# First cross attention of a decoder: each batch's key stack loaded in two halves of the key tiles, the first half issued in the middle of the batch that still uses the buffer

## The edit

The six key DMAs of a batch become two sets of six: keys 0 to 767 (tiles 0 to 5, 1536 bytes per row) and keys 768 to 1443 (tiles 6 to 11, 1352 bytes per row). For batch b + 2 the first set is issued as soon as batch b has issued the units of tiles 0 to 5; in SP's program it stands behind `load_kh` and ahead of `sp_mrow` of batch b + 1. The second set stays at the place of the old six. The two batches loaded ahead of the loop get both sets at once. PE waits for the sum of both.

```diff
--- before.py
+++ after.py
@@ -742,6 +742,7 @@
         assert MB.shape[1] == 128
         DH0 = 8.0 ** -0.5
         QDMA = 16 * 2 * len(TERMS)
+        KEYS = ((0, 128 * (KT // 2)), (128 * (KT // 2), S))
         UNITS = 4 * KT
         MAXU = 3 * TILES
 
@@ -880,7 +881,7 @@
 
             def body(b, u, more):
                 nxt, early = EARLY, 0
-                nc.tensor.wait_ge(kst_ld[u], loads_until(b, u, 96))
+                nc.tensor.wait_ge(kst_ld[u], loads_until(b, u, 192))
                 nc.tensor.wait_ge(va_ld[u], loads_until(b, u, 16))
                 nc.tensor.wait_ge(qs_ld, b * QDMA + QDMA)
                 nc.tensor.wait_ge(mrow_ld, b * 16 + 16)
@@ -1072,11 +1073,11 @@
                     nc.sync.dma_start(dst[r0:r0 + 8, 0:16 * L].rearrange("d (p s q) -> d p s q", p=8, s=2)[:, :, s, :],
                                       a["q_parts"][pq].rearrange("(p s d) n -> s d p n", s=2, d=8)[s][:, :, bass.ds(b * L, L)]).then_inc(done, 16)
 
-        def sp_keys(b, u):
+        def sp_keys(b, u, first, end):
 
             for t, (_, pk) in enumerate(TERMS):
-                nc.sync.dma_start(KST[u][16 * t:16 * t + 16, :, :],
-                                  a["k_parts"][bass.ds(b, 1), pk].rearrange("b (p i) n -> i (b p) n", i=16)).then_inc(kst_ld[u], 16)
+                nc.sync.dma_start(KST[u][16 * t:16 * t + 16, :, first:end],
+                                  a["k_parts"][bass.ds(b, 1), pk].rearrange("b (p i) n -> i (b p) n", i=16)[:, :, first:end]).then_inc(kst_ld[u], 16)
 
         def sp_values(b, u):
             nc.sync.dma_start(VFLAT[u], a["v_rows"][bass.ds(b, 1)].rearrange("b p n -> (b p) n")).then_inc(va_ld[u], 16)
@@ -1092,7 +1093,8 @@
             nc.sync.wait_ge(op_done, 2)
             nc.sync.wait_ge(kp_st, 16 * B)
             nc.sync.wait_ge(v_st, 16 * B)
-            sp_keys(0, 0)
+            for first, end in KEYS:
+                sp_keys(0, 0, first, end)
             sp_values(0, 0)
             nc.sync.wait_ge(one_row, 1)
             for u in range(2):
@@ -1104,7 +1106,8 @@
             nc.sync.wait_ge(qs_zero, 1)
             sp_queries(QS[0], qs_ld, 0)
             sp_mrow(0, 0, 1)
-            sp_keys(1, 1)
+            for first, end in KEYS:
+                sp_keys(1, 1, first, end)
             sp_values(1, 1)
             nc.sync.dma_start(packs["late"], a["pack_late"]).then_inc(ld["late"], 16)
             nc.sync.wait_ge(qs1_zero, 1)
@@ -1116,11 +1119,13 @@
                 if more == 2:
                     nc.sync.wait_ge(mx_mm, b * MAXU + MAXU)
                     load_kh(b + 2, u)
+                    nc.sync.wait_ge(unit_done, b * UNITS + 4 * (KT // 2))
+                    sp_keys(b + 2, u, *KEYS[0])
                 if more:
                     sp_mrow(b + 1, 1 - u, b * 2 + 2)
                 if more == 2:
                     nc.sync.wait_ge(unit_done, b * UNITS + UNITS)
-                    sp_keys(b + 2, u)
+                    sp_keys(b + 2, u, *KEYS[1])
                     nc.sync.wait_ge(acc_free, b + 2)
                     sp_values(b + 2, u)
             each_batch(body)
```

## The program it belongs to

```python
T = jnp.asarray(HEAD_DIM, Q.dtype) ** 0.5          # HEAD_DIM = 8, NUM_HEAD = 16
q = (Q @ Wq + bq) / T
k = K @ Wk + bk                                    # K = V = ctx_1024, 1444 rows per batch
v = V @ Wv + bv
q = q.reshape(b, -1, NUM_HEAD, HEAD_DIM)
k = k.reshape(b, -1, NUM_HEAD, HEAD_DIM)
v = v.reshape(b, -1, NUM_HEAD, HEAD_DIM)
scores = jnp.einsum('bqhd,bkhd->bhqk', q, k)
attn = jax.nn.softmax(scores, axis=-1)
out = jnp.einsum('bhqk,bkhd->bqhd', attn, v).reshape(b, -1, D_MODEL)
return out @ Wo + bo
```

## The kernel as it stood

| quantity | value |
|---|---|
| time, median of 3 runs | 1052.45 us (1051.73 to 1053.25) |
| profiled execution: its own time, its span | 1049.29 us, 1047.4 us |
| busy PE, DVE, ACT, POOL | 935.6, 693.0, 590.9, 412.1 us |
| granted TensorE clock, mean | 0.947 of full speed |
| SP's DMA queue (q1) | 41090 packets, 71.78 MB, 31.3% of the 16 DMA engines' span |
| loads from `k_parts` | 56 DMAs of 361.0 KB, median 10.8 us from issue to landing |
| loads from `v_rows` | 8 DMAs of 816.0 KB, median 20.7 us from issue to landing |

### One profiled run, no edit

How to read it: one execution, slowest core, us unless ns; L and a number is a source line. 1 busy time by engine, 2 the same in 40 slices (tenths; PEclk the granted TensorE clock), 3 DMA queues, 4 the chain that set the end, 5 groups by cost and what they waited for, 6 DMA issues and landing times.

```text
span 1047.4 us, 16359 instructions
## 1 busy us (share of the span) xinstructions
PE 935.6 (89%) x5516; PEld 557.2 (53%) x5558; DVE 693.0 (66%) x1083; ACT 590.9 (56%) x1165; POOL 412.1 (39%) x263
## 2 busy tenths in 40 slices
PE   6699989997789899899976988999999999998866
PEld 3345545553245444455543544777777777765444
DVE  3689888995967866687115544668668668753262
ACT  4467768773467666667935764443553453443254
POOL 3497666643101110110001110557767767665001
PEclk9879999997599999999999986899999999999899
DMA  2377677858589767697202001110100100100000
GB/s 68 111 251 258 215 256 233 307 186 153 106 171 138 89 107 113 108 130 88 47 30 67 2 1 57 57 29 29 57 28 28 56 28 0 29 1 0 1 1 16
DMA packets 47093, 95.65 MB, mean 91 GB/s; under 512 B 11233, under 2 KB 23425, under 8 KB 46898
## 3 DMA queue, kind: packets, MB, share of 16 engines
q1 hardware_dynamic: 41090, 71.78, 31.3%
q10 hardware_dynamic: 5936, 23.00, 6.1%
HBM read 78.01 MB, written 16.68 MB: 90 GB/s over the span
## 4 chain that ended last, share of the span: by engine, by line
PE 55%; DVE 6%; ACT 6%; issue 4%; SPq 2%; DMA 2%; POOL 2%; another core or an unknown queue 0%; POOLq 0%; ACTq 0%; DVEq 0%
PE ps L1460 10%; PE ps L1483 10%; PE ps L894 7%; PE ps L867 7%; PE ps L1427 4%; PE ps L836 4%; PE ps L927 3%; DVE arena L1012 2%; PE ps L1229 2%; SPq L1072 2%; ACT arena L1326 2%; PE ps L1440 1%; POOL arena L1572 1%; PE ps L1501 1%; DMA arena<-k_parts 1%
## 5 line engine op out<-in xcount | busy, mean ns | idle before, releaser
L1572 POOL TENSOR_TENSOR arena<-arena 128x800 f32<-128x800 f32 x96 | 185.1, 1928 | 113.1 <-ACT arena L1544 112.3
L953 ACT ACTIVATE arena<-ps 128x400 f32<-128x400 f32 (+1 forms) x384 | 168.1, 504 | 75.6 <-PE ps L894 72.8
L992 DVE TENSOR_REDUCE arena<-ps 128x1 f32<-128x512 f32 (+3 forms) x273 | 162.6, 653 | 55.0 <-remote 35.2
L1544 ACT ACTIVATE arena<-arena 128x400 f32<-128x400 f32 x192 | 101.2, 537 | 133.4 <-DVE arena L1606 133.1
L1606 DVE TENSOR_TENSOR arena<-ps,arena 128x400 f32<-128x400 f32 x192 | 106.5, 569 | 88.5 <-PE ps L1483 88.4
L1460 PE MATMUL ps<-arena 128*128 128x400 f32 (+1 forms) x384 | 150.6, 501 | 0.4 <-issue 0.4
L582 POOL TENSOR_TENSOR arena<-arena 128x800 f32<-128x800 f32 x63 | 118.6, 1899 | 44.0 <-DVE arena L690 26.8
L690 DVE TENSOR_TENSOR_SCAN arena<-ps,arena 128x400 f32<-128x400 f32 x128 | 119.6, 977 | 20.8 <-POOL arena L582 8.8
L894 PE MATMUL ps<-arena 97*128 97x200 bf16 (+1 forms) x768 | 118.0, 252 | 8.7 <-DMA arena<-k_parts 4.2
L836 PE MATMUL ps<-arena 128*128 128x512 bf16 (+3 forms) x278 | 110.5, 406 | 7.3 <-DVE arena L965 3.5
L313 PE MATMUL ps<-arena,weights_mamba 128*128 128x400 f32 x256 | 101.0, 518 | 0.0
(11 more groups left out here) (211 smaller groups left out, 1326.7 us busy)
## 6 DMA issues: line engine op xcount, KB each, us to landing
arena<-b_rows SPq DMA_DIRECT2D x64, 400.0 KB, 5.0
arena<-k_parts SPq DMA_DIRECT2D x56, 361.0 KB, 10.8
k_parts<-arena ACTq DMA_DIRECT2D x8, 1083.0 KB, 7.0
v_rows<-arena ACTq DMA_DIRECT2D x8, 816.0 KB, 10.8
arena<-v_rows SPq DMA_DIRECT2D x8, 816.0 KB, 20.7
ctxT<-ctx_t ACTq DMA_DIRECT2D x8, 722.0 KB, 9.4
ctxT<-ctx_t SPq DMA_DIRECT2D x8, 722.0 KB, 4.2
arena<-ctx SPq DMA_DIRECT2D x8, 704.0 KB
```

The source lines that it names most:

```text
L953: nc.scalar.activation(PT[kt % 2][0:n, g * HT:(g + 1) * HT], PS[0:n, QK_BANKS[g], 0:HT], ACT.Exp).then_inc(exp_done, 1)
L992: nc.vector.tensor_reduce(MX[0:m, t, c:c + 1], PS[0:m, max_bank(unit), 0:KC[c][1]], X_AXIS, ALU.max).then_inc(mx_read, 1)
L1572: nc.gpsimd.tensor_tensor(DS[0:n, :], PT5[kt % 2][0:n, :], (ZERO if kt == 0 else DS)[0:n, :], ALU.add).then_inc(ds5, 1)
```

## Expected

PE and the maxima on DVE were taken to bound a batch of about 31.4 us; +4.4 us at batch 1's start less 1.4 us of KH wait gave +3.0 us, so 1055.5 us, range 1051.5 to 1059.5.

## On the chip

Faster: a run takes 1.1% less time than it did.

The changed kernel takes 1042.88 us (median of 4; 1042.07 to 1047.03) where the kernel before takes 1052.09 us (median of 4; 1050.20 to 1053.25): a ratio of 0.989, 95% interval 0.9852 to 0.9927 (the quotient of the two medians, 0.991, lies inside it). It is faster, and the prediction was that it would be slower.

A forecast was written before the change was run, and what follows sets the result against it.

The forecast's parts named there:

- The place and kind of the loss: Start of batch 1: its maxima row lands behind the first half of batch 2's keys, 3.5 to 5 us late, say 4.4.
- only one wait of 1.4 us for KH could be won: From batch 1 on: KH lands sooner, which removes batch 1's 1.4 us wait; batch 0's 2.8 us stay.
- The steady batches: One batch, between sets of key DMAs (315.48 to 346.92 us): PE and the maxima on DVE bound it at about 31.4 us.
- halved rows move at the same rate: Key DMAs: 116 GB/s as before, 18.7 us in all, halves 10.0 and 8.7; a fifth slower would pass 1065 us.
- KH would land some 9 us sooner: From batch 1 on: less stands ahead of the queries and KH, so KH lands some 9 us sooner.
- No wait at later starts: Later batch starts: the half drains by 27 us into a batch, the row lands near 28, ahead of the end at 31.4.

## Looking back

### Why the prediction was wrong

The main cause of the measured outcome: in the kernel before, the six large key DMAs of a batch (361 KB each, 128 rows of 2888 bytes) occupied the 16 DMA engines for about 19 us at 118 GB/s, and two things came late by them: the load of the first key part (KH), which the maxima of a later batch need, and, as far as the traces tell, the blocks of PE's own program. Batches were up to 6 us longer than the 30.14 us that they take without these waits: from the maxima row of batch 1 to that of batch 6 it was 163.8 us, against 150.7 us in the changed kernel. Cutting the key DMAs into twelve, which the change did as a side effect, is enough to win this: cut alone and issued where the six had stood, the kernel took 1042.33 us, a ratio of 0.987 (0.983 to 0.992), as good as the change itself (0.989, and 0.992 with an interval of 0.989 to 0.996 when run again). Twelve DMAs with rows of full length gave 0.990 and twenty-four gave 0.977 (0.972 to 0.982), with not one stop or late load left. So the number of DMAs that the same bytes are cut into is what counts, not the row length.

Point by point:

- **The place and kind of the loss were right, its size too small.** It was said that the half of the keys issued in the middle of batch 0 would stand ahead of the row maxima of batch 1 (one small load) in a queue still full with the start-up loads, and that batch 1 would start about 4.4 us late. It started 7.1 us late. PE waited 3.0 us for the row, but KH, though issued ahead of the half, also landed later, and its wait grew from 2.8 to 5.2 us; each pause was followed by matmuls at the lower clock (0.50 from 312 to 314 us, 0.56 from 322 to 324 us). With the row issued ahead of the half, nothing else changed, the loop (from the first score matmul of batch 0 to the output projection) was 7.3 us shorter and the kernel took 1038.58 us, a ratio of 0.985.
- **That from batch 1 on only one wait of 1.4 us for KH could be won was the step that failed.** It took the two waits that the profile named as DMA (2.8 and 1.4 us) for all that DMA cost. 6.8 us more stood in the same list as "issue" and 1.9 us as a wait for ACT that was one for KH. From the row of batch 1 to that of batch 6 the change won 13.1 us, where 1.4 us were forecast. The "issue" time was PE standing still in the middle of a group of equal matmuls, in the longest case for 3.0 us after the eleventh of sixteen, while a 16 KB instruction packet was on DMA engines full of keys; that it was this packet that PE lacked is inferred. That these stops are owed to the key traffic was shown by taking each suspect away: with KH loaded first the waits for KH vanished and 7.9 us of stops stayed (1045.41 us); with about half of the key bytes left out as well, which also makes the DMAs smaller, the stops fell to 0.3 us (1036.61 us). The pauses cost clock as well: after the one of 3.0 us the granted clock was 0.50 for 2 us and more, and that batch took 6.0 us too long for 4.0 us of waits.
- **The steady batches were taken for bound by PE and DVE at 31.4 us.** That was one batch's length, 1.4 us of wait included. Without waits they take 30.14 us, and the batches before took 31 to 36. A row of batch lengths would have shown it: work that is the same in each batch and differs by 5 us is waiting for something.
- **That halved rows move at the same rate was wrong by 5%, to the good side.** The bytes of two halves, both issued at the old place, moved at 124 instead of 118 GB/s. (The 18.7 us for six DMAs were too low by 0.4 us at the stated 116 GB/s, as a KB in the profile is 1024 bytes.)
- **That KH would land some 9 us sooner was right.** It landed 15.4 to 16.4 us after the key DMA that starts a batch, and 25.5 to 27.2 us before the change.
- **No wait at later starts: right.** From batch 2 on the row arrived in time, and all batches took 30.14 us.
- **What the early issue did.** In batches 1 to 5 no stop was left in either trace of the changed kernel (the keys cut in two but issued at the old place left batches of up to 32.4 us; with the maxima row issued ahead of the half, one stop of 1.3 us was left), and at the start of batch 1 it cost 7.1 us. The sum is no gain over the cut alone, whose loop was 239.8 us against 245.4 and 245.2 us with the early issue.

Why smaller DMAs help fits what the Trainium skill says in "DMA: Bandwidth & Descriptors", section "Queues, rings and completion order": an engine takes turns between the queues it has work for, but drains a whole packet of one before it switches. If the rows that one DMA has on an engine make up such a packet, more and smaller DMAs mean shorter turns, and the stops with 6, 12 and 24 DMAs agree (6.5, 3.6 and 0 us); no trace here shows the turns themselves. The page "Runtime: NRT & Kernel Launch", section "Instruction fetch mechanics" of the Trainium skill, says that a sequencer refills its program in 16 KiB blocks by a DMA queue of its own, and that this is mostly hidden. The size of the blocks agrees with the trace (40 packets, 0.66 MB on the instruction queue). That they are mostly hidden does not hold for this loop, if the stops are rightly put down to them: PE stood still for 6.5 us of batches 2 to 5, once for 2.99 us.

The key traffic goes to 16 partitions per DMA. The Trainium skill's page "SBUF — State Buffer", section "Door 1: The DMA port swizzle", gives about 109 GB/s as the limit for partitions 0 to 15. With six DMAs the trace is near (118 GB/s), with twenty-four it is above (138 and 148 GB/s in two stretches). That smaller pieces let two terms, on different partitions, be in flight side by side would explain both; it is only argued here.

How late the instruction packet comes goes with the length of the stop. In batch 4 it began 15.4 us after the first key DMA with six DMAs (a stop of 3.0 us), 15.7 with twelve of whole rows (3.2), 14.1 with twelve of halved rows (1.6), 12.9 with half of the key bytes (none) and 7.1 with twenty-four (none).

Left open: why the packet came no earlier with twelve DMAs of whole rows than with six, and how much of the gain is the higher rate and how much the shorter turn. Nor does any run tell the size of a DMA from the pace of the issue, as more DMAs also take SP longer to issue (mostly 2.7 us for six, some 5.5 for twelve and 11 to 12.7 for twenty-four).

### What to carry to other kernels

When a long load and shorter urgent transfers share the DMA engines, cut the long load into more DMAs before moving it: twenty-four instead of six took 24 us off (1057.89 to 1033.71 us; 16.5 us of it show in the batches of the two traces), with no change of order. Time that the profile gives to "issue" in the middle of a group of equal instructions, while DMA is full, can be a late instruction block, and belongs in the sum as a cost of the DMA traffic. Before a load is moved forward, look at what is issued behind it, in the first and most loaded round too: here it was the row of maxima, and issuing that row ahead of the half took 7.3 us off the batches.

### What the runs showed of the hardware that was not expected

- PE stops in the middle of a group of equal matmuls, waiting for no data, when the DMA engines are full, for up to 3.15 us, and in batch 4 at the same matmul in five kernels (before, keys cut but issued at the old place, KH issued ahead of the keys, the maxima row issued ahead of the half, twelve DMAs with whole rows). That its instructions are what is late is inferred.
- The rate into 16 partitions rises with the number of DMAs for the same bytes and rows: 116, 127 and 139 GB/s with 6, 12 and 24, by the landings of the key DMAs.
- A load that is issued first does not land as if alone: KH in batch 0 took 5.1 us from issue to landing with only the maxima row issued behind it and 8.3 us with six key DMAs issued directly after it.
